# Two transformer layers with routed experts in one kernel: a new order on every engine, expert down products two pieces behind, and routing sums as constant-matrix products

**Trace summary.** How to read it: one execution, slowest core, us unless ns; L and a number is a source line. 1 busy time by engine, 2 the same in 40 slices (tenths; PEclk the granted TensorE clock), 3 DMA queues, 4 the chain that set the end, 5 groups by cost and what they waited for, 6 DMA issues and landing times.

```text
span 667.8 us, 16301 instructions
## 1 busy us (share of the span) xinstructions
PE 486.0 (73%) x6899; PEld 357.2 (53%) x6904; DVE 329.9 (49%) x760; ACT 259.6 (39%) x349; POOL 125.1 (19%) x142
## 2 busy tenths in 40 slices
PE   3844775767676857677679768769998889877835
PEld 2723554646455634434445346547587767764723
DVE  5756855374524664878473567245222623321151
ACT  3114314456544642362143232115641465347112
POOL 6437000000000002132212110711000110027010
PEclk9556788788968886595676665558897999898758
DMA  8631657355722355115452150266323534312010
GB/s 243 165 58 60 214 167 152 104 118 130 158 91 88 98 77 74 19 36 76 72 73 43 27 77 3 65 192 153 97 90 99 162 111 130 95 61 53 14 48 16
DMA packets 49552, 63.57 MB, mean 95 GB/s; under 512 B 9396, under 2 KB 41012, under 8 KB 49460
## 3 DMA queue, kind: packets, MB, share of 16 engines
q1 hardware_dynamic: 46440, 55.97, 35.3%
q0 software_dynamic: 3040, 6.56, 3.8%
HBM read 38.33 MB, written 8.26 MB: 70 GB/s over the span
## 4 chain that ended last, share of the span: by engine, by line
PE 38%; DVE 20%; issue 16%; SPq 9%; ACT 6%; POOL 6%; DMA 5%; ACTq 0%; POOLq 0%; DVEq 0%
SPq L299 6%; POOL sorted_x L1456 4%; PE ps_turn L349 4%; PE ps_turn L358 4%; DMA xg<-sorted_x 4%; PE ps_proj L768 3%; PE ps_proj L617 2%; PE ps_score L697 2%; PE ps_score L760 2%; PE ps_proj L742 2%; DVE tsum L1200 2%; PE ps_proj L610 2%; PE ps_score L725 2%; DVE gm L1197 2%; SPq L326 1%
## 5 line engine op out<-in xcount | busy, mean ns | idle before, releaser
L915 ACT ACTIVATE pT<-ps_score 128x1024 f32<-128x1024 f32 x64 | 65.6, 1025 | 28.6 <-PE ps_score L725 16.4
L392 POOL TENSOR_TENSOR ys<-ys,wblock 128x256 f32<-128x256 f32 x24 | 17.4, 725 | 310.9 <-ACT ys L377 310.9
L1290 DVE TENSOR_REDUCE gm<-ps_score 128x16 f32<-128x1024 f32 x32 | 39.1, 1221 | 63.0 <-PE ps_score L697 62.9
L1197 DVE TENSOR_REDUCE gm<-ps_score 128x8 f32<-128x1024 f32 x32 | 39.1, 1222 | 62.6 <-ACT pT L906 62.5
L358 PE MATMUL ps_turn<-wblock,xn 128*128 128x128 f32 x384 | 57.8, 313 | 12.1 <-ACT xn L371 12.1
L358 PEld LDWEIGHTS ps_turn<-wblock,xn 128*128 128x128 f32 x384 | 54.0, 224 | 17.4 <-ACT xn L371 15.7
L349 PE MATMUL ps_turn<-xgT,wblock 128*128 128x128 f32 x384 | 58.5, 316 | 0.3 <-ACT xgT L366 0.3
L349 PEld LDWEIGHTS ps_turn<-xgT,wblock 128*128 128x128 f32 x384 | 55.3, 229 | 2.6 <-issue 1.7
L371 ACT ACTIVATE xn<-xn 128x1024 f32<-128x1024 f32 x24 | 25.3, 1055 | 58.9 <-DVE xn L385 58.9
L906 ACT ACTIVATE pT<-ps_score 128x1024 f32<-128x1024 f32 x32 | 32.6, 1020 | 39.0 <-PE ps_score L554 38.8
L385 DVE TENSOR_TENSOR xn<-ps_turn,wblock 128x512 f32<-128x512 f32 x48 | 31.9, 685 | 14.7 <-PE ps_turn L349 14.2
(11 more groups left out here) (294 smaller groups left out, 964.1 us busy)
## 6 DMA issues: line engine op xcount, KB each, us to landing
wblock<-in_L_we SPq DMA_DIRECT2D x48, 578.0 KB, 4.5
qT<-xs SPq DMA_DIRECT2D x48, 64.0 KB
xg<-sorted_x SPq DMA_DIRECT2D x24, 128.0 KB, 5.6
sorted_y<-ys SPq DMA_DIRECT2D x24, 128.0 KB, 1.8
q2raw<-xn SPq DMA_DIRECT2D x48, 64.0 KB
eq<-xs SPq DMA_DIRECT2D x36, 64.0 KB
ek<-xl SPq DMA_DIRECT2D x36, 64.0 KB
sorted_x<-moe POOLq DMA_DIRECT2D x2, 768.0 KB, 8.5
```

Of the source, the lines that this page charges most:

```text
L915: nc.scalar.activation(pT[:, n % 2, :], SLOT[PLACE["p2", L, b, u]], ACT.Exp).then_inc(s.p, 1)
L1197: nc.vector.tensor_reduce(gmx[b % 2][:, t, :].rearrange("p (a r) -> p a r", a=2)[:, :, 4 * hf:4 * hf + 4], SLOT[PLACE["p1", 0, b, n]].rear ...
L1290: nc.vector.tensor_reduce(gm[:, b % 2, :].rearrange("p (a m r) -> p a m r", a=2, m=NU)[:, :, m, :], SLOT[PLACE["p1", 1, b, m]].rearrange(" ...
```

**Old kernel.**

| what | us |
|---|---|
| median of 3 runs (lowest to highest) | 671.32 (670.61 to 672.29) |
| profiled execution, its own time | 669.64 |
| its span | 667.8 |
| TensorE matmul busy | 486.0 |
| VectorE busy | 329.9 |
| ScalarE busy | 259.6 |
| GpSimd busy | 125.1 |

**Computes.**

```python
xn = _layernorm(x, axis=-1)
s = _L0_attn_ref(xn, ...)          # 16 heads of width 8, window of 65 keys, logits scaled by a "fitness" over the sequence
g = _silu(_L0_ffn_ref(xn, ...))    # one of 8 experts for each token: 128 -> 512 -> 128, GELU
x = x + s * g
xn = _layernorm(x, axis=-1)
s = _L1_attn_ref(xn, ...)          # LayerNorm, blended windows of 64, out projection, residual, then a dense MLP 128 -> 512 -> 128
g = _silu(_L1_ffn_ref(xn, ...))    # one of 8 experts for each token, ReLU
x = x + s * g
```

**Patch.**

1. **Down product.** `pe_down` moves from the end of step s + 1 to step s + 2, ahead of the scores and behind the row turns, out projections and logits. It writes the upper half of the turn bank in place of the up bank. `vec_bias` goes to the start of VectorE's step s + 1, `act_hidden` to the end of ScalarE's step s + 1, `act_out` and `pool_bias` to s + 2, the store to s + 3. `act_turn` moves behind the exponentials and also waits for the down product of the group before.
2. **Loads.** Rows and weights get semaphores of their own. Rows of group g + 2 are loaded at s + 1, once group g is turned; weights at s + 3. The groups of layer 0 stand two steps earlier.
3. **Order.** On TensorE the out projections, the turned fitness and the row turns come before the scores. On VectorE splits, values, fitness, outputs and the dense MLP's output come before the maximum; the last piece of a period's heads behind other work.
4. **Routing.** One product gives the tile counts turned round; VectorE copies them; three products (with the triangle, and with two constant matrices) give each token's place among all tiles and each expert's total. `running` goes. The constants grow by 200 columns of float32.
5. **End.** The joins of the last layer all move to step (10, 4), behind the norm; their four tanh are issued together at (10, 0) into another tile. Statistics are taken tile by tile. The last sequence is joined straight from the product, in halves in two banks, and stored in halves.

```diff
-GROUP_AT = [at(1, 6), at(1, 8), at(1, 10), at(2, 1), at(2, 3), ...
+GROUP_AT = [at(1, 4), at(1, 6), at(1, 8), at(1, 10), at(2, 1), ...
-FIRST_LOADS = {at(1, 2): 0, at(7, 0): 1}
+FIRST_LOADS = {at(1, 1): 0, at(7, 0): 1}
...
             def act_turn(self, ac, g):
                 if g >= 1:
                     ac.wait_ge(self.up, 2 * g)
+                    ac.wait_ge(self.down, g)
...
             def count_routes(L):
-                te.matmul(ED[:, 0:P], earlier, one, start=True, stop=True)
-                te.matmul(ED[:, P:2 * P], ones[:, :], one, start=True, stop=True).then_inc(r_cnt, 1)
+                te.matmul(ED[:, 0:P], one, ones[:, :], start=True, stop=True).then_inc(r_tot, 1)
+            def count_earlier(L):
+                te.wait_ge(r_totk, L + 1)
+                te.matmul(ED[:, P:2 * P], earlier, one, start=True, stop=False)
+                te.matmul(ED[:, P:2 * P], totals, tile_before, start=False, stop=True)
+                te.matmul(ED[:, 2 * P:2 * P + NE], totals, tile_sum, start=True, stop=True).then_inc(r_cnt, 1)
@@ tensor_program, in a step @@
-                    if s in GROUP:
-                        ex.pe_turn(te, GROUP[s], edb)
...
+                    if 0 <= b0 - 1 < B and u in (4, 6):
+                        project_out(f, 0, b0 - 1, u // 2 - 2)
...
+                    if 0 <= b1 < B and k == 8:
+                        turn_max(b1)
+                    if s in GROUP:
+                        ex.pe_turn(te, GROUP[s], edb)
+                    if s - 2 in GROUP:
+                        ex.pe_down(te, GROUP[s - 2], edb, s in GROUP)
...
-                    if s - 1 in GROUP:
-                        ex.pe_down(te, GROUP[s - 1], exb)
@@ scalar_program, in a step @@
-                    if s in GROUP:
-                        ex.act_turn(ac, GROUP[s])
...
+                    if s in GROUP:
+                        ex.act_turn(ac, GROUP[s])
+                    if s - 2 in GROUP:
+                        ex.act_out(ac, GROUP[s - 2])
...
-                    if s in GROUP:
-                        ex.act_hidden(ac, GROUP[s])
+                    if s - 1 in GROUP:
+                        ex.act_hidden(ac, GROUP[s - 1])
@@ vector_program, in a step @@
+                    if s - 1 in GROUP:
+                        ex.vec_bias(dv, GROUP[s - 1])
...
-                    if 0 <= b0 < B and k < NU:
-                        reduce0(b0, k)
-                    if 0 <= b1 < B and k < NU:
-                        reduce1(b1, k)
...
+                        if k == 3:
+                            mean_square(b0 + 1)
+                        if k == 4:
+                            rms_inverse(b0 + 1)
+                        if k in (5, 6):
+                            normalise(b0 + 1, k - 5)
...
+                    if 0 <= c < B - 1 and k == 10:
+                        mlp_out(c)
...
+                    if 0 <= b0 < B and k < NU:
+                        reduce0(b0, k)
+                    if 0 <= b1 < B and k < NU:
+                        reduce1(b1, k)
...
-                    if s in GROUP:
-                        ex.vec_bias(dv, GROUP[s])
-                    if s in LAST_JOIN:
-                        join(1, LAST_JOIN[s])
+                    if s == at(10, 4):
+                        for n in range(B):
+                            join(1, n)
+                        last_out()
@@ sync_program, in a step @@
-                    if s - 2 in GROUP:
-                        g = GROUP[s - 2]
+                    if s - 3 in GROUP:
+                        g = GROUP[s - 3]
                         ex.store(sp, g)
                         if g % NG + 2 < NG:
-                            ex.load(sp, g + 2)
+                            ex.load_weights(sp, g + 2)
+                    if s - 1 in GROUP and GROUP[s - 1] % NG + 2 < NG:
+                        g = GROUP[s - 1]
+                        sp.wait_ge(ex.turned, g + 1)
+                        ex.load_rows(sp, g + 2)
```

More of the change, by code:

```diff
@@ L315, in __init__ @@
             def __init__(self):
-                self.loaded = [sem(f"x_in_ring{n}") for n in range(2)]
+                self.rows_in = [sem(f"x_rows_in_ring{n}") for n in range(2)]
+                self.loaded = [sem(f"x_weights_in_ring{n}") for n in range(2)]
                 self.turned, self.kept = sem("x_turned"), sem("x_turned_kept")
@@ L345, in pe_up @@
                 te.wait_ge(self.kept, g + 1)
+                te.wait_ge(self.loaded[g % 2], 32 * (g // 2 + 1))
                 for n, (bank, used) in enumerate(((EX, up_bank), (ED, turn_bank))):
@@ L765, in mlp_down @@
                 misc.take(te, m1.out, c + 1)
+                if c == B - 1:
+                    exb.take(te, m1.out, c + 1)
                 for t in range(NT):
+                    o = (EX if c == B - 1 and t >= 2 else M)[:, t * D:(t + 1) * D]
                     for ch in range(FC):
-                        ins = te.matmul(M[:, t * D:(t + 1) * D], hidden[:, ch, t * P:(t + 1) * P],
+                        ins = te.matmul(o, hidden[:, ch, t * P:(t + 1) * P],
                                         W["L1_mw2"][:, ch * D:(ch + 1) * D], start=(ch == 0), stop=(ch == FC - 1))
-                ins.then_inc(m1.dn, 1)
+                    if t % 2 == 1:
+                        ins.then_inc(m1.dn, 1)
             te.wait_ge(in_["first"], 16)
@@ L1108, in pick_expert @@
                     st(onehot(pickA))
-                    st(nc.vector.tensor_scalar(pick8b[:, :, :], pick8b[:, :, :], -3e38, None, ALU.mult))
-                    st(nc.vector.tensor_tensor(pick8b[:, :, :], pick8b[:, :, :], gate[:, :, :], ALU.add))
+                    st(nc.vector.scalar_tensor_tensor(out=pick8b[:, :, :], in0=pick8b[:, :, :], scalar=-3e38, in1=gate[:, :, :],
+                                                      op0=ALU.mult, op1=ALU.add))
                     first_best(pickB, pick8b[:, :, :])
@@ L1139, in tile_experts @@
+                st(nc.vector.tensor_tensor(before_tile[:, :, :], before_tile[:, :, :], pick8b[:, :, :], ALU.mult))
+                st(nc.vector.tensor_reduce(posf[:, :], before_tile[:, :, :], AX.X, ALU.add))
+                nc.vector.tensor_copy(pos[:, :], posf[:, :]).then_inc(r_pos, 1)
+            def tile_experts():
+                st(nc.vector.tensor_tensor(count8[:, :], first8[:, :], tiles8[:, :], ALU.add))
                 st(nc.vector.tensor_tensor(reached[:, :, :], tile_no[:, :, None].broadcast_to([P, NXT, NE]),
@@ L1366, in vector_program @@
             pick_expert(0)
+            keep_totals(0)
+            positions(0)
+            tile_experts()
             keep_folded()
-            got = tile_experts(0)
-            positions(got)
             keep_out_bias()
```

272 lines of the change are left out of this document (136 added, 136 removed).

**Outcome.** Run time went down by 4.5%.

The changed kernel took 647.14 us (median of 4 runs, 640.0 to 653.55) against 671.58 for the kernel before, run beside it. Some executions fall into a slower, disturbed state; they are left out of every ratio and stretch here, which is why the ratio is better than the medians make it: **0.9548**, 95% interval 0.9512 to 0.9585, or 641 us at 671.3. The profiled execution took 640.0, its span is 638.2.

A forecast was written before the change was run, and what follows sets the result against it. No engine full, all waiting in turn, VectorE's maximum 62.5 us for the tanh. 5 + 17.5 + 3.4 + 2.7 + 2.5 + 9.2 = 40.3 off 669.64 gives 629.3, or 631 on the runs' footing; range 604 to 660.

The forecast's parts named there:

- Step 1, routing: Routing before the first scores: scatter 3.0 us earlier, `pos` 5.5 us behind `pick8b` instead of 7.7; the beginning gains nothing.
- Step 2, period 1: Period 1: rows issued before the packs, weights between them; 5 us less including routing, bounds 0 and 11.3.
- Step 3, periods 2 and 3: Periods 2 and 3: GELU behind the tanh, so the maximum waits less; 17.5 us less, bounds 0 and 35.0.
- 8 x 4.37: Periods 2 and 3: eight groups times VectorE's 4.37 us wait, 35.0, the upper bound; half was taken, 17.5.
- Step 4, periods 4 to 6: Periods 4 to 6: out projection ahead of scores, its sum ahead of the maximum, 3.4 us; second routing, 2.7.
- Step 5, periods 7 to 9: Periods 7 to 9: TensorE 84% busy, little idle time from groups; 2.5 us less, bounds 0 and 16.
- Step 6, the end: The end: joins no longer in front of sums, statistics by tile, fewer last operations; 9.2 us less, bounds 7 and 10.
- the cover: The end: the four joins, 8.7 us, lie behind the norm beside the dense MLP, covered by VectorE's 11.86 us wait.
- my two 1.85: The end: a join in front of the sum loses 1.85 us for one tile, and the same for the next.
- The middle stays as it was: Rival for the middle periods: waits only move, ends and second routing pay 11.9 us, so 659; chance 0.17.
- The clock comes back: Rival for TensorE's granted clock: fewer pauses raise it to 0.85, 22 us more gained, 609; chance 0.13.
- Scores stand behind the down product: Rival for layer 0's 12 groups: down products, about 2.05 us each, delay the scores; slower, 684; chance 0.06.

The follow-up runs named there:

- routing_alone: The kernel before with only the new routing, its products using constant matrices; ratio 1.006 to the kernel before.
- chain_alone: The kernel before with only the new chain of a group, at its old steps, rows and weights loaded apart; ratio 1.0056 to the kernel before.
- order_alone: The kernel before with only the new order of everything but the groups, some work shifted by a step; ratio 0.9494 to the kernel before.
- end_alone: The kernel before with only the new end: joins together, statistics by tile, last outputs in halves, gathers later; ratio 0.9944 to the kernel before.
- old_chain: The changed kernel with a group's old chain, old steps and old weight loading, rows still loaded early; ratio 0.9019 to the kernel before.

**Why the prediction was right or wrong.**

The time was in the range and on the right side (641 for 631 by the ratio), but that is in good part luck: wrong steps of opposite sign hide in it. By the stretches, 40.3 us less were forecast and 29.6 came. The middle gave 17.7 more than its steps said, mostly for another reason than theirs, and the rest gave 28.4 less.

- **What bounds the kernel.** VectorE's maximum did wait 62.5 us for the tanh, though that was not its only wait of this size (66.7 for `wtot` and 62.9 for the scores of layer 1). That shortening this wait would shorten the kernel was the error from which the rest follows. Only the next scores wait for the maximum itself, and they waited 5.2 us in all; I did not ask what stood behind it in VectorE's queue.
- **Step 1, routing.** 5.0 us in place of 5.5, and worth nothing by itself: right about the beginning (no gain), wrong in crediting the second routing with 2.7 (from period 4 to the end routing_alone is 5.4 us longer than before).
- **Step 2, period 1.** -5 forecast, +8.3 measured. The rows did go first, but I took the weights' place "between the two packs" as early enough. The step even named TensorE's wait for the first group's weights and did not price it. With w1 early the period is 10.9 shorter in the profile, with the groups two steps later 13.7, though the latter moves a group out of it.
- **Step 3, periods 2 and 3.** -17.5 forecast, -25.1 measured, and the reason was wrong: chain_alone gives 5 us there, order_alone 27. Half of 8 x 4.37 was a sum for a mechanism that delivered less than a third of it.
- **Step 4, periods 4 to 6.** -6.1 forecast, -16.2 measured. Here order_alone gives 2.1 and routing and end alone give nothing, yet every kernel with the three together has 12 to 16. The bounds, built on the 3.6 and 3.2 of the earlier trace rows and 3 for the routing, did not hold, then; why the three need each other there stays open. One thing goes with it: the granted clock there is 0.67 to 0.71 in the table's kernels with all three and 0.60 to 0.64 in those with a part or none, and TensorE is busy 118 to 121 us in place of 124 to 129. So some 5 us may be the clock's; whether it is cause or result is not shown.
- **Step 5, periods 7 to 9.** -2.5 forecast, +7.5 measured, outside my bounds of 0 to 16 on the wrong side. I had no loss in them, though the rival with the down product ahead of the scores described one. I had set it for layer 0; the loss came in layer 1, where TensorE is 83% busy. It is the new chain's: chain_alone is 10.2 us longer than before from period 7 on, and with the old chain the changed kernel is 17 us shorter there.
- **Step 6, the end.** -9.2 forecast, -6.0 in the stretch. The rule by tile worked: the last two sums are 3.16 apart (4.93 before), the joins run from 621.92 to 631.54 beside the MLP, and VectorE waited 1.79 for the product behind the last of them, so the cover held. The interval ahead of it stayed at 4.96, and VectorE waits 2.74 for a projection in it, not for a join; in end_alone both are 3.1, but the first sum comes later. So one of my two 1.85 was not there to be had.

Of the rivals, "The middle stays as it was" fell: the middle lost 41 us. "The clock comes back" was slight: 0.69 for 0.64, 0.85 for 0.82 in periods 2 and 3. "Scores stand behind the down product" foresaw a loss that came, in the other layer and hidden by a larger gain; that it works as the rival says is not shown.

**What to carry to other kernels.**

Ask of a long wait what stands *behind* the waiting instruction in its queue, and who waits for that: 26 us of TensorE's waits in four rows told more than the 62.5 us of the wait itself. There are two cures, and here they came together: put short work that others need ahead of an instruction that waits, if its own inputs are there by then (the norm's were not, and cost VectorE 18 us), or let the other engine ask for it a step later. A new order on TensorE alone made the kernel slower. A longer pipeline (down product one step later) is not free: it shortens the time that a ring's next load has, and here it cost 10 to 17 us where TensorE is nearly full. Split a change that gains: here one part of four gave all of it by itself, and with another put back (and its groups at their old steps) the kernel is 5.5% faster.

**What had not been expected.**

The same 578 KB weight block lands in a median of 5.3 us in the changed kernel and in old_chain, 4.5 before; the two issued among packs in 92 to 108 us of the changed kernel took 6.7 and 8.7. A load's time is not a constant to plan a one-step lead by. SP takes 7.8 to 9.4 us to issue one packing of 12 transfers, and that issue holds 6% of the last chain before, 5% in the changed kernel, 7% in old_chain, and 8 to 11% in the three kernels with split weights. As waits between engines go, that queue comes forward.
